# Relative attention: the bias product of each head group's last key block moves from VectorE to GpSimd

**Profiler page.** One profiled execution on the slowest core, in us unless ns is written; L12 is line 12 of the kernel. 1 busy time (PEld: TensorE's weight loads), 2 busy tenths in 40 slices (PEclk: granted clock), 3 DMA queues, 4 the chain that ended last, 5 costly groups with the idle time before them and its releaser, 6 DMA issues. The chain is left out here.

```text
span 5754.7 us, 93963 instructions
## 1 busy us (share of the span) xinstructions
PE 4800.2 (83%) x29740; PEld 2431.8 (42%) x29836; DVE 3545.8 (62%) x7234; ACT 3406.5 (59%) x5486; POOL 1369.7 (24%) x1388
## 2 busy tenths in 40 slices
PE   6999769479898849938888677899999999999757
PEld 2222269434444429912222255343343334333345
DVE  5344464577777775457777761667666666765561
ACT  5999645335555544538888523656666666666423
POOL 1110037424344306722333055000000000000037
PEclk8999879779999978979999778999999999999879
DMA  3222222313323312232222324000000000000123
GB/s 84 66 66 54 52 54 49 80 49 94 95 83 93 96 46 53 46 96 51 53 64 54 84 42 87 1 0 0 0 0 0 0 0 0 0 0 0 39 59 55
DMA packets 227984, 265.41 MB, mean 46 GB/s; under 512 B 36842, under 2 KB 194378, under 8 KB 221320
## 3 DMA queue, kind: packets, MB, share of 16 engines
q1 hardware_dynamic: 184276, 194.85, 12.9%
q0 software_dynamic: 43392, 66.57, 6.5%
HBM read 163.86 MB, written 96.65 MB: 45 GB/s over the span
## 5 line engine op out<-in xcount | busy, mean ns | idle before, releaser
L3901 ACT ACTIVATE prob_wide<-slot_wide 128x1024 f32<-128x1024 f32 x512 | 493.9, 1016 | 150.7 <-PE slot_wide L3787 150.7
L2172 ACT ACTIVATE prob_decay<-slot_decay 128x640 f32<-128x640 f32 x512 | 359.0, 706 | 341.6 <-PE slot_decay L2019 340.4
L996 ACT ACTIVATE prob_rms<-slot_rms 128x1024 f32<-128x1024 f32 x512 | 503.6, 1088 | 57.5 <-PE slot_rms L839 55.1
L3258 POOL DMA_INDIRECT xg_choice_b<-xn_rows_choice_b,ids_choice_b x64 | 61.0, 954 | 1989.4 <-DVE ids_choice_b L3524 1970.5
L2506 DVE TENSOR_TENSOR slot_decay<-slot_decay,dtab_decay 128x512 f32<-128x512 f32 (+3 forms) x1024 | 454.3, 494 | 128.2 <-PE slot_decay L1998 102.3
L996 ACT ACTIVATE prob_relative<-slot_relative 128x1024 f32<-128x1024 f32 x512 | 497.6, 1046 | 48.7 <-PE slot_relative L839 47.1
L3787 PE MATMUL slot_wide<-qT_wide,kT_wide 64*128 64x512 f32 x2048 | 509.7, 616 | 2.7 <-ACT prob_wide L3901 2.7
L1361 DVE TENSOR_TENSOR prob_relative<-prob_relative,rtab_relative 128x1024 f32<-128x1024 f32 (+1 forms) x256 | 394.8, 1548 | 130.8 <-ACT prob_relative L996 122.7
L3800 PE MATMUL obank_wide<-prob_wide,v_wide 128*64 128x512 f32 x2048 | 467.7, 598 | 1.8 <-DVE zT_wide L3972 1.8
L3958 DVE TENSOR_TENSOR sums_wide<-sums_wide,prob_wide 128x1024 f32<-128x1024 f32 x256 | 313.6, 1225 | 31.3 <-ACT prob_wide L3901 2.7
L3874 ACT ACTIVATE rinv_wide<-rbank_wide 128x512 f32<-128x512 f32 x128 | 76.4, 597 | 409.5 <-PE rbank_wide L3811 409.5
(11 more groups left out here) (849 smaller groups left out, 10270.8 us busy)
## 6 DMA issues: line engine op xcount, KB each, us to landing
scratch_decay<-parts_decay SPq DMA_DIRECT2D x192, 128.0 KB, 2.4
qst_decay<-scratch_decay SPq DMA_DIRECT2D x128, 128.0 KB
scratch_rms<-parts_rms SPq DMA_DIRECT2D x96, 128.0 KB, 2.4
kst_rms<-scratch_rms POOLq DMA_DIRECT2D x96, 128.0 KB, 5.6
kst_decay<-scratch_decay SPq DMA_DIRECT2D x192, 64.0 KB
kin_decay<-scratch_decay SPq DMA_DIRECT2D x192, 64.0 KB
scratch_relative<-parts_relative SPq DMA_DIRECT2D x96, 128.0 KB, 2.4
kst_relative<-scratch_relative POOLq DMA_DIRECT2D x96, 128.0 KB, 6.1
```

Source lines behind the costliest of these rows:

```text
L996: nc.scalar.activation(prob[:, Q % 2, p:G:2, at:at + m], slot[:, u % 3].rearrange("p (k c) -> p k c", k=2)[:, :, 0:m], ACT.Exp).then_inc(e ...
L2172: nc.scalar.activation(prob[:, Q % 2, j, 0:c1 - c0], slot[:, u % 3, c0:c1], ACT.Exp).then_inc(exp_done, 1)
L3901: nc.scalar.activation(prob[:, Q % 2, u % 4, :], slot[:, u % 2, :], ACT.Exp).then_inc(exp_done, 1)
```

**Starting point.**

| what | value |
|---|---|
| median of three runs | 5751.54 us |
| the profiled execution: its own time, its span | 5756.51 us, 5754.7 us |
| TensorE matmul (PE) busy in the span | 4800.2 us, 83% |
| VectorE (DVE), ScalarE (ACT), GpSimd (POOL) busy in the span | 62%, 59%, 24% |
| relative attention, first to last exponential | 2548.1 to 3212.6 us |
| PE, ACT, DVE, POOL busy in 2600 to 3200 us | 526.29, 526.12, 461.65, 178.57 us of 600 |
| granted TensorE clock in 2600 to 3200 us | 0.99 of full |

**Reference program.**

```python
B, S, _ = hidden_states.shape
qkv = hidden_states @ W_qkv
qkv = qkv.reshape(B, S, 3, NUM_HEADS, HEAD_DIM)
qkv = jnp.transpose(qkv, (0, 3, 2, 1, 4))
q, k, v = (qkv[:, :, 0], qkv[:, :, 1], qkv[:, :, 2])
scores = jnp.einsum('bhqd,bhkd->bhqk', q, k)
scores = scores + compute_bias(rel_emb, S, S)     # a value per head and bucket of (key - query)
attn = jax.nn.softmax(scores.astype(jnp.float32), axis=-1).astype(scores.dtype)
out = jnp.einsum('bhqk,bhkd->bhqd', attn, v)
out = jnp.transpose(out, (0, 2, 1, 3)).reshape(B, S, EMBED_DIM)
return out @ W_out
...
x = x + _L1_attn_a_ref(_layernorm(x, axis=-1), ...)
```

**Patch.** For the last key block of each head group (odd `Q`, `half` 1) the product on `prob` is made by GpSimd in place of VectorE. It stands at the same place of the list. GpSimd counts it on a semaphore of its own, `last_banded`; the other three products of a group stay on VectorE and on `banded`, of which there are now three a group. TensorE waits for one or the other ahead of `PV`.

```diff
+        last_banded = sem("last_banded")
...
# TensorE, PV
                         if relative:
-                            pe.wait_ge(banded, c * 2 * QUADS + 2 * Q + (i + 1))
+                            if kp and i:
+                                pe.wait_ge(last_banded, c * (QUADS // 2) + (g + 1))
+                            else:
+                                pe.wait_ge(banded, c * (3 * QUADS // 2) + 3 * g + (2 * kp + i + 1))
...
# GpSimd
+                    if step == "BAND" and a[0] % 2 and a[1]:
+                        Q, half = a
+                        c = b if 4 * Q + 3 + 2 * half < UNITS else o
+                        pool.wait_ge(exp_done, c * UNITS + 4 * Q + 2 * half + 2)
+                        lo = TPB - 2
+                        v = prob[:, Q % 2, :, half * S + lo * P:(half + 1) * S].rearrange("p (k x) s -> p k x s", k=2)
+                        nc.gpsimd.tensor_tensor(v, v, of_group(rtab, Q // 2)[:, :, :, 0:2 * P], ALU.mult
+                                                ).then_inc(last_banded, 1)
...
# VectorE
-                    if step == "BAND":
+                    if step == "BAND" and not (a[0] % 2 and a[1]):
```

**Predicted.** ScalarE (exponentials) and TensorE (scores and value product) were taken to set the pace together, tied by order. Sum: 5751.5 + 140 (stall) + 20 (lower clock) = 5912 us, range 5865 to 5955.

**Effect.** Run time went up by 2.7%.

The changed kernel takes 5907.63 us (median of eight runs, 5905.96 to 5908.51), against 5752.19 us of the kernel before in the same job: 155.4 us more, ratio 1.0268, 95% interval 1.0257 to 1.0279.

The account below looks back on a forecast made before the run.

Parts of the forecast that it names:

- GpSimd's place in the list decides: In GpSimd's order, STACK at unit 13 precedes group 1's product at unit 17; that place decides the cost.
- The chain of times: Group 1 in the sequence shown: L1317 ends 2875.15, release 2879.5, transfers issued by 2882.8, product ends 2885.1; PV slips about 9.3 us.
- Nothing hides it: On ScalarE and TensorE: nearly all of the 140 us is on the path, as three score buffers let neither run on.
- The lower clock after the stall: On TensorE, idle for 9 us: a lower granted clock, 1 to 1.5 us a sequence, about 20 us in all.
- The other three groups: Products of groups other than 1 meet a free GpSimd with 1 to 2 us of slack: 0 to 0.5 us each.
- VectorE's relief: On VectorE, a 1.21 us product less four times a sequence; claimed to about cancel the other three groups' cost.
- stall term: Late PV of group 1 in the fifteen of sixteen sequences that have a STACK: 15 x 9.3 = 140 us.

**Why the prediction was right.**

Each sequence has four head groups, 0 to 3, and each group ends with one value product on TensorE, which waits for the bias product that was moved. GpSimd's squares for the next sequence stand at the same place of every sequence, and serve as the mark to count from.

The main cause: GpSimd's product for group 1 comes after GpSimd's own wait for stored data and its issue of the key loads, and TensorE, and ScalarE behind it, stand still until it is done. In the changed kernel TensorE's value product waits 147.6 us for GpSimd's product, and stands idle 136.9 us longer in all than before, out of a loss of 155.4. With that one product put back on VectorE the kernel took 5766.1 us; with it alone on GpSimd, 5903.9; before, in the same job, 5754.2.

The steps of the prediction, one by one:

- **That GpSimd's place in the list decides, not its speed.** Right. With all four products on GpSimd and only the step of the key loads moved behind the product of group 1, the kernel took 5771.4 us, 17 above before. With no product on GpSimd, but group 1's signal sent through it at the same place, it took 5875.6, 121.5 above before. The Trainium skill says the same of the queues: PSUM — Partial Sum Buffer, section "Engine vs sequencer instructions", has those of ScalarE, VectorE and GpSimd as strictly first in, first out. The traces agree: in every sequence looked at, GpSimd's product for group 1 starts as the last load's record ends (2897.52 after 2896.95 + 0.58). The product's own length comes on top: with group 1's product alone made by GpSimd, the value product starts some 2.2 us later than with the signal alone, 33 us in fifteen sequences, where the two kernels lie 28 us apart.
- **The chain of times: VectorE's last part 1.2 us earlier, 4.37 us to GpSimd's release, 3.3 us of load issues, a product of 2.3 us, so 9.3 us later.** Right in kind, and each size close. In the changed kernel the part ends at 2889.94, 10.22 us after the squares where it was 11.24, so 1.02 us earlier and not 1.2; the release is at 2894.21 (4.27), the loads are issued by 2897.53 (3.3), and the product takes 2.38. The value product starts 20.24 us after GpSimd's squares instead of 10.73: 9.51 us late, or 143 us in fifteen sequences, where 140 were predicted.
- **Nothing hides it, as three score buffers let neither engine run on.** Right that nothing hides it; no run changed the number of buffers. ScalarE's copy waits 11.29 us for the value product and VectorE's next product 12.70 us for an exponential, in the same stall. The sequence grows from 41.0 to 51.1 us.
- **The lower clock after the stall costs 1 to 1.5 us a sequence, 20 us in all.** The event was right, the size was not: this is the mis-sized term. After the stall the granted clock is 0.53 for about 4 us and eight matmuls take 1.93 us in place of 1.07. ScalarE's copy waits for them and starts 0.87 us later for it (2.00 us after the value product's start, not 1.13). That is 13 us in fifteen sequences, not 20; the busy time of all value products grew by 14.9. TensorE's other slow work there costs nothing: ScalarE has two copies to make and finished scores in front of it, and its next seven exponentials run 6.75 us without a gap, as in the kernel before. The forecast also put nothing for what the stall gives back. Before, VectorE's product for group 2 took 1.94 us beside a subtraction of GpSimd, and group 2's value product waited for it. In the changed kernel the way from ScalarE's copy to that value product is 0.48 us shorter, 7 us in all. With only group 1's product on GpSimd, VectorE's product for group 2 took 1.23 us, so this came with the stall and not with moving group 2's product.
- **The other three groups cost 0 to 0.5 us each and VectorE's relief cancels it.** Right within the changed kernel: from group 2's to group 3's value product it is 8.98 us against 8.89. But that does not hold outside it: apart from the 1.0 us by which it shortens the stall, the relief is worth nothing that a run shows. With those three on GpSimd and group 1 on VectorE the kernel took 12 us more than before, though VectorE had three products fewer. 0.09 us a sequence are lost where group 2's product waits for the load issues, and 0.43 at group 3, where TensorE waits 0.61 us for a product of 2.58. In the changed kernel group 2 meets no wait, because the loads were issued during the stall. Why group 3 loses less there stays open.

Sum: 143 for the stall, 13 for the slow value product behind it, 7 given back at group 2, 1 for group 3: 150 of the 152.8 by which the stretch from the layer's first to last exponential grew (664.5 to 817.3 us). The two profiled executions as wholes lie only 147.5 us apart (5754.7 and 5902.2), as the rest of the kernel, which the edit leaves alone, came out 5.3 us shorter in the second. The forecast of 5912 was 4 us high, and that closeness was in part luck. The clock term was 7 too large, and the 7 given back were not in the sum; a stall term 3 too small and some 6 us that stand in no term made up for most of it.

**What to carry to other kernels.**

A share of 24% busy says nothing of whether an engine is free at the moment that work is due. Before moving work to such an engine, find what stands ahead of it in that engine's own list: a wait for a DMA there becomes a wait of everyone who needs the new work. Here one step of the list, moved by four units, was worth 138 us (a loss of 155.4 against one of 17.3), and the 1.2 us product taken off VectorE brought no gain in any run.

**What the runs showed of the hardware.**

- An elementwise operation of GpSimd and work of VectorE hold each other up. In the kernel with the key loads moved, VectorE's cast of 128x512 to bf16 took 1.90 us while GpSimd multiplied, and 0.41 in the kernel before; its 128x1024 product took 2.83 us and 1.23 undisturbed; and GpSimd's own product took 3.90 us where 2.4 is usual. The kernel before has it too: VectorE's 128x1024 product took 1.94 us beside GpSimd's subtraction of 128x512. The Trainium skill (SBUF — State Buffer, section "SBUF: two separate sides") describes a port pair shared by the two engines that one of them holds for a whole instruction while the other is blocked. The numbers agree: VectorE's product ends at 2878.38, 2.25 us before GpSimd's end at 2880.63, and the cast ends 0.29 after that. Not all work of VectorE is held up: VectorE's subtraction with one input in PSUM took 0.68 us during the same product of GpSimd, as in the kernel before.
- A semaphore signal of GpSimd got through at least 0.7 us before the end of the record of the DMA issue ahead of it, while a product began only at that end. So a signal and a product put at the same place of a list do not come at the same time.
- Behind the stall of group 1, mostly of some 9.5 us in the changed kernel and of 7.3 us with the signal alone, TensorE resumed at its lower level in all fifteen sequences of both: 1.93 or 1.94 us for the eight matmuls, in place of 1.07.
